# Node numbers and score exponentials through PSUM in a two-layer graph network, with turned sums in the bank of turned one-hots and TensorE's sums moved ahead of turning

### What is the reference?

```python
Q_h = (x @ Wq + bq).reshape(N, H, D)
K_h = (x @ Wk + bk).reshape(N, H, D)
V_h = (x @ Wv + bv).reshape(N, H, D)
E = (edge_attr @ We + be).reshape(-1, H, D)
score = K_h[src_idx] * Q_h[dst_idx] / jnp.sqrt(D) * E
score = jnp.exp(jnp.clip(score.sum(-1, keepdims=True), -5.0, 5.0))
wV = jax.ops.segment_sum(V_h[src_idx] * score, dst_idx, num_segments=N)
Z = jax.ops.segment_sum(score, dst_idx, num_segments=N)
h_out = wV / (Z + 1e-06)
```

### What was edited?

The row of node numbers 0 to 63 is copied once into PSUM and the second layer's one-hots are compared against that copy. ScalarE writes each group's exponential twice: into PSUM, beside the edge products, where VectorE reads it, and into SBUF, where TensorE reads it. The edge products of group g therefore wait until the values of group g-2 are weighed. The turned sums move from bank 7 to bank 4, which the turned one-hots also use, with waits between the two. TensorE sums the values of group g-1 before it turns the one-hot of group g+2, no longer after it.

```diff
@@ -147,7 +147,9 @@
         ps_q = [banks[:, 2 + b, 0:G * D] for b in range(2)]
         ps_t = banks[:, 4, 0:2 * P]
         ps_sum1 = [banks[0:W1, 5 + b, 0:WIN] for b in range(2)]
-        ps_z = banks[:, 7, 0:CT * W1].rearrange("p (a b) -> p a b", b=W1)
+        ps_z = banks[:, 4, 0:CT * W1].rearrange("p (a b) -> p a b", b=W1)
+        ps_exp = [banks[:, b, G * D:G * W1].rearrange("p (a b) -> p a b", b=HEADS) for b in range(2)]
+        ps_iota = banks[:, 7, 0:WIN]
 
         s_src = [sem(f"s_src{b}") for b in range(2)]
         s_dst = sem("s_dst")
@@ -196,6 +198,7 @@
         s_row1 = [sem(f"s_row1_{r}") for r in range(R1)]
         s_ea = [sem(f"s_ea{r}") for r in range(RE)]
         s_qw = [sem(f"s_qw{r}") for r in range(RE)]
+        s_iota = sem("s_iota")
         s_oh1 = sem("s_oh1")
         s_tr1 = sem("s_tr1")
         s_oht = sem("s_oht")
@@ -206,6 +209,7 @@
         s_red = sem("s_red")
         s_clip = sem("s_clip")
         s_exp1 = sem("s_exp1")
+        s_weight = sem("s_weight")
         s_vals = sem("s_vals")
         s_sum1 = sem("s_sum1")
         s_add1 = sem("s_add1")
@@ -480,8 +484,9 @@
                     nc.tensor.matmul(ps_qkv[k % 2], x1t[:, u * P:(u + 1) * P], wqkv_sb[:, :],
                                      start=True, stop=True).then_inc(s_qkv, 1)
 
-            def turn_sums(c, n_added):
+            def turn_sums(c, n_added, n_turned):
                 pe.wait_ge(s_add1, n_added)
+                pe.wait_ge(s_oht, n_turned)
                 if c and c % RINGC == 0:
                     pe.wait_ge(s_fold1, c // RINGC)
                 if c:
@@ -529,7 +534,7 @@
                     b, r = g % 2, g % RE
                     pe.wait_ge(s_ea[r], 16 * (g // RE + 1))
                     if g >= 2:
-                        pe.wait_ge(s_pe, g - 1)
+                        pe.wait_ge(s_vals, g - 1)
                     for u in range(tiles_of_group(g)):
                         last = nc.tensor.matmul(ps_e[b][:, u * D:(u + 1) * D], ea[:, r, u, :], we_sb[:, :],
                                                 start=True, stop=True)
@@ -546,10 +551,12 @@
                                                 qw[:, r, :], start=True, stop=True)
                     last.then_inc(s_qe, 1)
 
-                def turn_onehot(g):
+                def turn_onehot(g, turned):
                     pe.wait_ge(s_oh1, g + 1)
                     if g:
                         pe.wait_ge(s_oht, g)
+                    if turned:
+                        pe.wait_ge(s_quot, turned)
                     for j in range(2):
                         last = nc.tensor.transpose(
                             ps_t[:, j * P:(j + 1) * P],
@@ -559,6 +566,7 @@
                 def sum_values(g):
                     b, n = g % 2, tiles_of_group(g)
                     pe.wait_ge(s_vals, g + 1)
+                    pe.wait_ge(s_weight, g + 1)
                     if g >= 2:
                         pe.wait_ge(s_add1, g - 1)
                     for u in range(n):
@@ -566,24 +574,24 @@
                                                 start=u == 0, stop=u == n - 1)
                     last.then_inc(s_sum1, 1)
 
-                turn_onehot(0)
+                turn_onehot(0, 0)
                 edge_products(0)
                 query_rows(0)
-                turn_onehot(1)
+                turn_onehot(1, 0)
                 for g in range(NG + 1):
                     if g + 1 < NG:
                         edge_products(g + 1)
                         query_rows(g + 1)
-                    if g + 2 < NG:
-                        turn_onehot(g + 2)
                     if g:
                         sum_values(g - 1)
+                    if g + 2 < NG:
+                        turn_onehot(g + 2, sum(last_group(c) + 3 < g for c in range(NC)))
                     for c in range(NC):
                         if last_group(c) + 3 == g:
-                            turn_sums(c, last_group(c) + 1)
+                            turn_sums(c, last_group(c) + 1, min(g + 3, NG))
                 for c in range(NC):
                     if last_group(c) + 3 > NG:
-                        turn_sums(c, last_group(c) + 1)
+                        turn_sums(c, last_group(c) + 1, NG)
                 pe.nop(nofuse=True)
             with pe.If(irregular(pe, PE_ENGINE)):
                 for c in range(NC):
@@ -597,7 +605,7 @@
                                      stop=True).then_inc(s_proj, 1)
                 for c in range(NC):
                     pe.wait_ge(s_back1, 16 * (c + 1))
-                    turn_sums(c, 0)
+                    turn_sums(c, 0, 0)
                 pe.nop(nofuse=True)
 
         @block.scalar
@@ -682,9 +690,10 @@
                 def exp_scores(g):
                     b, n = g % 2, tiles_of_group(g)
                     act.wait_ge(s_clip, g + 1)
+                    nc.scalar.activation(ps_exp[b][:, 0:n, :], score[:, b, 0:n, :], ACT.Exp).then_inc(s_exp1, 1)
                     if g >= 2:
                         act.wait_ge(s_sum1, g - 1)
-                    nc.scalar.activation(vals[:, b, 0:n, D:W1], score[:, b, 0:n, :], ACT.Exp).then_inc(s_exp1, 1)
+                    nc.scalar.activation(vals[:, b, 0:n, D:W1], score[:, b, 0:n, :], ACT.Exp).then_inc(s_weight, 1)
 
                 copy_onehot(0)
                 copy_onehot(1)
@@ -775,7 +784,7 @@
 
             def make_onehot1(g):
                 n = tiles_of_group(g)
-                V.tensor_tensor(onehot1[:, g % RO, 0:n, :], iota_w[:, 0:WIN].unsqueeze(1).to_broadcast([P, n, WIN]),
+                V.tensor_tensor(onehot1[:, g % RO, 0:n, :], ps_iota.unsqueeze(1).to_broadcast([P, n, WIN]),
                                 rel[:, g, 0:n].unsqueeze(2).to_broadcast([P, n, WIN]), ALU.is_equal).then_inc(s_oh1, 1)
 
             for b in range(XP):
@@ -935,7 +944,7 @@
                     dve.wait_ge(s_exp1, g + 1)
                     V.tensor_tensor(vals[:, b, 0:n, 0:D].rearrange("p a (h d) -> p a h d", d=HD),
                                     rows[:, r, 0:n, D:2 * D].rearrange("p a (h d) -> p a h d", d=HD),
-                                    vals[:, b, 0:n, D:W1].unsqueeze(3).to_broadcast([P, n, HEADS, HD]),
+                                    ps_exp[b][:, 0:n, :].unsqueeze(3).to_broadcast([P, n, HEADS, HD]),
                                     ALU.mult).then_inc(s_vals, 1)
 
                 def edge_scores(g):
@@ -983,6 +992,8 @@
 
                 dve.wait_ge(s_sum, NG)
                 dve.wait_ge(s_norm, NC)
+                V.tensor_copy(ps_iota, iota_w[:, 0:WIN]).then_inc(s_iota, 1)
+                dve.wait_ge(s_iota, 1)
                 make_onehot1(0)
                 make_onehot1(1)
                 for g in range(NG + 2):
```

### What did one profiled run look like?

One profiled execution on the slowest core, in us unless ns is written; L12 is line 12 of the kernel. 1 busy time (PEld: TensorE's weight loads), 2 busy tenths in 40 slices (PEclk: granted clock), 3 DMA queues, 4 the chain that ended last, 5 costly groups with the idle time before them and its releaser, 6 DMA issues.

```text
span 5212.3 us, 46750 instructions
## 1 busy us (share of the span) xinstructions
PE 2854.5 (55%) x13152; PEld 2566.5 (49%) x13152; DVE 2164.7 (42%) x5595; ACT 838.6 (16%) x1958; POOL 3246.7 (62%) x3330
## 2 busy tenths in 40 slices
PE   2433444444444343434566766667676777766676
PEld 2333333333333333333466666666666666666666
DVE  4333333433433433334344444444444444444444
ACT  1212222222222222212101110110110111011001
POOL 6666666666666666666466656656666666666664
PEclk7666666666676666666666666666666666666656
DMA  3111111111111111111233333333333333333333
GB/s 93 38 38 38 36 43 38 36 37 42 39 38 42 37 37 37 43 39 37 59 104 102 107 99 105 103 100 106 101 103 102 105 105 103 104 103 102 103 102 84
DMA packets 289435, 376.50 MB, mean 72 GB/s; under 512 B 153301, under 2 KB 195958, under 8 KB 289174
## 3 DMA queue, kind: packets, MB, share of 16 engines
q0 software_dynamic: 132864, 245.03, 19.7%
q1 hardware_dynamic: 156310, 128.41, 8.6%
HBM read 353.82 MB, written 19.32 MB: 72 GB/s over the span
## 4 chain that ended last, share of the span: by engine, by line
another core or an unknown queue 47%; PE 26%; issue 13%; DVE 11%; ACT 3%; DVEq 1%; ACTq 0%
PE banks L502 8%; PE banks L545 6%; PE banks L534 4%; PE banks L565 3%; PE banks L554 3%; DVE onehot L773 2%; DVE sums L892 1%; PE banks L480 1%; DVE ex L880 1%; DVE prod L944 1%; ACT vals L687 1%; ACT onehot_t L680 1%; DVE merged L804 1%; DVE score L959 1%
## 5 line engine op out<-in xcount | busy, mean ns | idle before, releaser
L417 POOL DMA_INDIRECT rows<-key_value,src_i x1661 | 1628.7, 981 | 1051.7 <-DVE vals L936 518.9
L417 POOL DMA_INDIRECT rows<-in_x,src_i x1661 | 1616.5, 973 | 883.8 <-issue 521.0
L502 PE MATMUL banks<-ex,onehot 128*128 128x192 f32 x3322 | 895.5, 434 | 1350.5 <-DVE ex L880 840.7
L502 PEld LDWEIGHTS banks<-ex,onehot 128*128 128x128 f32 x3322 | 774.8, 261 | 1456.0 <-issue 1451.3
L545 PE MATMUL banks<-qw,onehot_t 128*128 128x192 f32 x1664 | 581.4, 496 | 468.5 <-ACT onehot_t L680 383.2
L890 DVE TENSOR_TENSOR sums<-sums,banks 64x192 f32 x416 | 143.0, 344 | 1342.7 <-remote 1136.1
L545 PEld LDWEIGHTS banks<-qw,onehot_t 128*128 128x128 f32 x1664 | 426.9, 294 | 497.4 <-ACT onehot_t L680 406.3
L534 PE MATMUL banks<-we_sb,ea 97*128 97x96 f32 x3322 | 660.0, 363 | 1.2 <-issue 1.1
L534 PEld LDWEIGHTS banks<-we_sb,ea 97*128 97x128 f32 x3322 | 611.3, 274 | 0.0
L930 DVE TENSOR_TENSOR prod<-rows,banks 128x384 f32<-128x384 f32 x416 | 229.3, 551 | 919.5 <-remote 681.1
L565 PEld LDWEIGHTS banks<-onehot,vals 128*104 128x104 f32 x3322 | 576.4, 266 | 1.2 <-DVE vals L936 1.1
(11 more groups left out here) (98 smaller groups left out, 1431.8 us busy)
## 6 DMA issues: line engine op xcount, KB each, us to landing
ea<-in_edge_t SPq DMA_DIRECT2D x415, 192.0 KB
rows<-in_x,src_i POOLq DMA_INDIRECT x1661
rows<-key_value,src_i POOLq DMA_INDIRECT x1661
qw<-query SPq DMA_DIRECT2D x832, 24.0 KB
key_value<-qkv SPq DMA_DIRECT2D x24, 384.0 KB
x<-in_x SPq DMA_DIRECT2D x7, 672.0 KB, 9.1
query<-qkv SPq DMA_DIRECT2D x24, 192.0 KB
out<-outs SPq DMA_DIRECT2D x24, 192.0 KB
```

Of the source, the lines that this page charges most:

```text
L417: pool.indirect_dma_start(out=to[0:n, r, u, :], out_offset=None, in_=table, in_offset=bass.IndirectOffsetOnAxis(ap=src_i[0:n, g * G + u:g ...
L502: last = nc.tensor.matmul(ps_sum0[b], onehot[:, r, u, :], ex[:, b, u, :], start=u == 0, stop=u == n - 1)
```

### How fast was the old version?

| | us |
|---|---|
| median of 3 runs | 5192.55 (5169.95 to 5200.71) |
| profiled execution: its own time / its span | 5213.81 / 5212.3 |
| GpSimd busy | 3246.7 (62%) |
| TensorE matmul busy / weight load busy | 2854.5 (55%) / 2566.5 (49%) |
| VectorE busy | 2164.7 (42%) |
| ScalarE busy | 838.6 (16%) |

### What did the forecast say?

The prediction took GpSimd's pace, 5.11 us a group in the second layer, as the floor, with the TensorE-VectorE loop adding 1.25 us. From 5192 us it took 20 for gather issues and 60 for idle time: about 5112 us, range 4960 to 5230.

### Faster or slower?

Change in run time: +1.0%.

The kernel became slightly slower: 5240.12 us median of 10 runs (5213.53 to 5264.26) against 5187.44 us of before in the same comparison, a ratio of 1.0105 with a 95% interval of 1.0077 to 1.0132. The profiled execution took 5223.31 us at a span of 5221.5 us; that of before took 5213.81 us. In before the first weighing of the second layer starts at 2564.3 us, so the layer fills the last 51% of the span and not 46%, and the window of 2800 to 5150 us holds 369 of its 416 groups.

What follows compares the result with a forecast made beforehand.

Steps and rivals of the forecast that it cites:

- The new wait closes a loop: Second layer: edge products waiting for the weighing close a loop of some 4.7 us, below GpSimd's 5.11, so not binding.
- way to the other side: Later wait takes TensorE's lead, hiccups stall both engines: 0.3 us a group over 415 groups, 5310 us; slower by over 1% 0.18.
- Sums ahead of turning: TensorE, second layer: sums fill part of 327.5 us idle ahead of turning one-hots and leave the query rows' way; 60 us won.
- Reads from PSUM: GpSimd's gather issues, second layer: mean falls from 0.98 to about 0.95 us, at most 45 us, about 20 us counted.
- GpSimd's own pace: Second layer: 5.11 us a group is the floor; the loop between TensorE and VectorE adds 1.25 us, making 6.37.

Runs made afterwards that it cites:

- run 97: Not a label of a follow-up run: in "such a run 97% of the updates", run means GpSimd's unbroken gathers and 97% is before's share over 0.5 us late.

### Why was the prediction wrong?

The forecast was 5112 us, faster by 1.5%; measured was 5240 us against 5187 us, slower by 1.05% (0.8 to 1.3%), outside its range of 4960 to 5230 us.

The main cause: the change makes TensorE's edge products wait until the values of two groups before are weighed. That wait alone, put into the old kernel, took it to 5262.69 us against 5201.09, a ratio of 1.0127 (1.0065 to 1.0189), as much as the whole change costs.

In the changed kernel the wait closes a loop through TensorE, ScalarE and VectorE of 6.32 us a group at the lower TensorE clock. Edge products wait for the weighing; query rows, sums and the turning follow them in TensorE's order; ScalarE copies the turned one-hot and only then takes the exponential; and the next weighing waits for that exponential. 248 of 366 groups of the second layer took 6.0 to 6.5 us. With half of the second layer's gathers left out of both kernels, the old one took 4107 us and the new one 4757 us, with the same 6.32 us from weighing to weighing: the change costs 650 us, part of it by the clock, where the gathers don't hold the layer.

In the full kernels only 53 us of it shows, because the old kernel lost almost as much in another way: TensorE's semaphore updates come late while GpSimd issues gathers back to back. Its groups alternated between 3 to 5 us and 8 to 11 us, 6.36 us on average against 6.43 after.

Step by step:

- *The new wait closes a loop of edge products 1.97, query rows 1.54 and 1.2 us, some 4.7 us, below GpSimd's 5.11, so it does not bind.* This is the step that failed, in two ways. It does bind, even where the loop is as short as forecast: in the old kernel with this wait alone, undisturbed groups took 5.03 us, below GpSimd's 5.11, yet the edge products stood idle for 679.9 us on the weighing and the kernel was 1.27% slower. This fits the way to the other side that the prediction named: where TensorE's updates come late, the wait leaves it no lead to work on. And in the changed kernel the loop is longer than it was drawn. The durations were right, but the weighing needs the exponential, which ScalarE issues behind the copy of the turned one-hot. That adds the sums (1.53 us), the turning (0.63 us) and the copy and exponential up to the weighing. From the timeline: weighing to edge products 0.71, edge products to query rows 1.78, to sums 1.33, to turning 1.33, to the copy 0.67, to the exponential 0.26, to the weighing 0.24 us, together 6.32.
- *Sums ahead of turning fill idle time and leave the way to the query rows, worth 60 us.* The idle time did vanish, 327.5 us to 4.5. But the sums went into the way to the exponential. With the new order kept and the new wait taken away (the exponentials in a bank of their own, the node numbers read from SBUF again), the kernel was at 1.0125 of before; with the old order put back in the changed kernel it was at 1.0070. Idle time ahead of an instruction is not time on the path: here it only moved ahead of the edge products, as 639.3 us.
- *Reads from PSUM shorten the gather issues, worth 20 us.* The shortening came, the gain did not. The mean fell from 981 to 945 ns, but GpSimd then waited the longer for the weighing, 613.7 us after 462.0. In before, 107 gather issues began while a weighing ran and took 1.26 us on average; after the change 32 did, none over 0.95 us. The Trainium skill ("GPSIMD Engine Reference", Key points) says that GpSimd shares its SBUF interfaces with VectorE and contends with VectorE instructions that have two SBUF inputs. The traces agree. How many issues meet the weighing depends on the rhythm, though: with only the wait changed and both operands still in SBUF, 13 did, and the mean was 952 ns.
- *GpSimd's own pace of 5.11 us is the floor, and the loop between TensorE and VectorE adds 1.25 us to it.* The sum was right, the reading was not. Those 1.25 us were no steady loop but stops of several microseconds: a copy on ScalarE that started 5.55 us after the turning was recorded as done, released at 3981.80 together with VectorE at 3981.83. The waits of before name "remote" for 1197.2 us of ScalarE's time ahead of that copy, though it waits for no DMA, and the page before put 47% of its chain down to "another core or an unknown queue"; the prediction has no term for either.
- *The strongest way to the other side: the later wait takes TensorE's lead, 5310 us.* This was the right suspect and the right mechanism, with a guessed price of 0.3 us a group. The wait alone in the old kernel gave 5262.69 us against 5201.09, which is 0.15 us for each of 415 groups. Slower by over 1% had been given a chance of 0.18.

Why the wait was needed at all: the exponentials went into the banks of the edge products. The Trainium skill ("PSUM — Partial Sum Buffer", PSUM bank collisions raise a hardware error) says that two engines must not use one bank and quadrant at once, whatever the columns, so the edge products may not be written before the exponentials beside them are read. No run here shows such a collision.

What stays open: the 650 us are those of the whole change; the second exponential and the reads from PSUM were not tried alone, and the loop is named by its timeline. The wait is shown to be enough for the slowdown, not to be all of it: with the wait taken away and the new order and the second exponential kept, the kernel was as slow (1.0125). Nor are the 53 us shown to be the price of the 6.32 us loop. Cutting the loop in one place did not beat the kernel before. With the exponentials ahead of the copy the ratio was 1.0042, with the old order 1.0070; both lost the 6.32 us groups and got 8 us ones back, with TensorE's updates late again. And it was not separated whether the issue of the gathers on GpSimd or their traffic holds the updates, since leaving gathers out takes both away.

### What carries over to other kernels?

When a change adds a wait, draw the loop through every engine's issue order, not only through the data: an instruction that needs nothing of its neighbour still stands in line behind it, and here that made 4.7 us into 6.32. A loop that is shorter than the slowest engine's pace can still cost time when one of its links is late now and then, as it takes away the lead that covered for it. When very different arrangements of a stage end at the same time per step, look for what they share; taking half of one suspect's work out of both kernels turned a difference of 53 us into one of 650. A wait named "remote" on an instruction that waits for no DMA is worth a look at the semaphore's sender.

### What did the runs show of the hardware?

TensorE's semaphore updates can come several microseconds after the matmuls are recorded as done, and then several within 0.3 us. In the kernels with all gathers this goes with unbroken runs of indirect gathers on GpSimd: over 8 us into such a run 97% of the updates were over 0.5 us late in before, over 6 us into it all of them in after, and within its first 2 us at most 9% in either. The median of the late ones was 4.2 us in before. It does not take long runs: in the old kernel with half of the gathers, a third of the updates (342 of 1046) were over 0.5 us late, by a median of 1.19 us, in runs of 2.2 us on average. TensorE's own unbroken work doesn't explain it (none of 51 updates 6 to 13 us into such work was late in after), nor does its higher clock alone: in after with the turning first, the two groups from 3974.62 to 3984.5 ran at the lower clock, and the second one's turning was copied 3.03 us late. With half of the gathers left out, the share over 2 us late fell from 573 of 1236 to 31 of 1046, and the layer ran at a granted clock of 0.89 (2800 to 4000 us) against 0.62 (2800 to 5150 us).

A gather issue on GpSimd that began while VectorE weighed the values from two SBUF operands took 1.26 us on average (107 in before); with one of the operands in PSUM it took 0.95 us (32 in after), as any other.
